# Reordering three helpers in the second attention of a two-layer transformer: the maxima's transfers, the stores of the next queries, and a LayerNorm step on GpSimd

## The chip, the cores and the metric

The kernel runs on one core of a Trainium2 chip. The metric is the device time of one execution in microseconds. Engines are called as in the profile: PE (TensorE), DVE (VectorE), ACT (ScalarE), POOL (GpSimd), SP (SyncE, which here only issues DMAs).

## What is computed

The input x has 16 batches of 128 tokens with 256 features. Four residual layers follow each other, each on the LayerNorm of x:

```python
x = x + xattn0(layernorm(x), ctx)                  # one head of 256, new keys joined to cached ones
x = x + moe(layernorm(x))                          # 16 experts, top 2, and 2 shared experts
x = x + xattn1(layernorm(x), ctx)                  # 16 query heads, 4 key heads, head size 16
x = x + ternary_ffn(layernorm(x))                  # 256 -> 1024 -> 256, silu(up) * gate
```

The third one is the "second attention" of this document. Its queries and keys are indexed by feature (T = 256 positions), a head has only 16 values, and it runs for 16 batches:

```python
q, k, v = Wq @ xn + bq, Wk @ ctx + bk, Wv @ ctx + bv      # per batch, heads of 16
q, k = rope(q), rope(k)
attn = softmax(q @ k.T / 4)                                # per head, 256 x 256
x = x + Wo @ (attn @ v) + bo
```

## The kernel before, in words

All five engines walk the same hand-made list `PIECES` (`front() + experts() + attention()`), and each engine does its own part of a piece, or nothing. A piece stands in the list once, so its place fixes its order in five queues at once, and each queue is strictly in order: an instruction that waits holds up everything behind it on its engine. Places in the list have no times; semaphores set those.

The second attention works through four groups (g = 0 to 3) of four batches. A group has eight steps (o = 0 to 7), a step is s = 8g + o, and a step has four quarters (n = 0 to 3; side[0] to side[3] are what `around` adds at the end of each quarter). The pieces of a quarter:

- `max`: PE multiplies queries with keys (L1128, 48 rows), DVE reduces the result to row maxima (L1886, tile M). Two PSUM tiles a quarter.
- `msplit`, `mt`, `stack`, once in two steps: DVE splits the maxima of 16 score tiles in two terms (L1894, L1896), PE transposes them (L1389), DVE copies them to `mrows` (L1904), and POOL issues two DMAs (L936) that lay them as two more rows under the queries. The wait for the copy to `mrows` is in `stack` on POOL.
- `st`: the scores with their maxima taken off (PE, L1128, 50 rows: the two more rows), three steps behind `max`. The first `st` of every second score tile waits for the DMAs of `stack`; ACT makes exp of them (L1075), `pv` multiplies with the values (PE), and ACT's `take` copies the result into U (L1087).
- `take` on SP, once in four tiles: four DMAs of the softmax sums (L782), then four of the numerators (L788).
- `inv`: DVE inverts the sums (L1909), SP stores them in DRAM (L794), waits until they have landed, and loads them four times, broadcast (L799). `nd`: POOL waits for these and multiplies twice (L928). `o1`: PE applies Wo (four matmuls), waiting for each half of `nd`; `o1s`: DVE adds to acc and takes LayerNorm statistics (L1916, L1472, L1477).
- `rows4`: POOL makes 1/sqrt(var + eps) (`normalise`, L835 and L837), DVE normalises (L1485). `xt4` (PE, L1140) and the FFN of the group follow in steps 15 and 16, and 23 and 24, where `pauses(s)` is true and no `st` runs.
- `q1`, `q1r`: PE projects the queries of the next group, DVE adds rope (L1873), and DVE or POOL splits them in three bf16 terms (`split_queries`, L569 to L579, on POOL for all batches but 0, 1 and 3). SP's own part `q1` was tied to the piece `q1r`: it waits for the split, stores it in `q_scratch` (L761), and after each second batch waits for the stores and issues six loads (L773) into the other query buffer, needed when the next group starts.
- `gather`: POOL issues eight indirect DMAs (L911) for two pairs of batches; `combine` on DVE (L1851) uses them in the next group's second step.

PSUM tiles of `max`, `q1`, `mt` and `o1` go round three banks, `st` round four. The places in the list before the change, for a group g with a next one (q1 and q1r for batch t to t + 3, n the second pair of the group before):

| piece | place before | place after |
|---|---|---|
| stack | every second step, end of n = 2, after side[2] | the same step, in n = 1 right after mt |
| q1 t, q1r t, q1 t+1, q1r t+1 | o3 s1, o3 s2, o3 s3, o4 s0 | o3 s0, o3 s1, o3 s2, o3 s3 |
| q1 t+2, q1r t+2, q1 t+3, q1r t+3 | o4 s1, o4 s2, o4 s3, o5 s0 | o4 s2, o4 s3, o5 s0, o5 s1 |
| SP's stores and loads of queries | with q1r | o5 s3 (two), o6 s1 (two) |
| nd, o1, o1s (second pair) | o5 s1, o6 s1, o6 s2 | o4 s3, o5 s2, o5 s3 |
| rows4 | o6 s3 | o6 s0 |
| eight gathers | o5 s3 | o6 s2 |

`inv` of the second pair stays at o4 s1.

Of the kernel before, what the change touches and what calls it, by code (L numbers as in the profile page):

```python
# [21 lines left out]
NG = B // GB  # L22
# [36 lines left out]
LATE = SHARED_FIRST + PAIRS  # L59
# [37 lines left out]
STEPS = NG * SPG  # L97


def pauses(s):  # L100

    g, o = divmod(s, SPG)
    return o == SPG - 1 and 1 <= g <= NG - 2 or o == 0 and 2 <= g <= NG - 1


def scores():

    at, t = [], 0
    for s in range(STEPS + 2):
        room = 0 if pauses(s) else STEPS if s > STEPS else min(2, max(0, s - 2 - t))  # L110
        at.append(list(range(t, min(t + room, STEPS))))
        t += len(at[-1])
    return at
# [34 lines left out]
def experts():  # L148

    among = {0: [("turned",), ("total",)], 1: [("starts",), ("keys", 0)], 2: [("blocks",), ("rowsin",)], 3: [("ct", 1)], 4: [("abs", 0)], 5: [("wsum", 0)], 6: [("ct", 2), ("tails",)],  # L150
             7: [("pos",)], 18: [("raw", 1)], 20: [("abs", 1), ("ct", 3)], 22: [("wsum", 1)], 30: [("raw", 2)]}
    for k in range(QUARTERS):
        among[12 + 2 * k] = [("quant", 0, k)] + among.get(12 + 2 * k, [])
        among[24 + 2 * k] = [("quant", 1, k)] + among.get(24 + 2 * k, [])
    among[LATE - 1] = [("gather", 0), ("abs", 2)]
    among[LATE] = [("wsum", 2)]
    among[LATE + 2] = [("combine", 0), ("combine", 1), ("rows2", 0), ("gather", 1)]
    among[LATE + 3] = [("q1", 0), ("q1", 1), ("q1r", 0), ("q1r", 1)]
    among[LATE + 4] = [("combine", 2), ("combine", 3), ("rows2", 1)]
    p = [("xt2", 3), ("route", 3), ("gates", 3), ("rank", 3), ("hidden", 0), ("split", 0), ("spot", 3),  # L160
         ("hidden", 1), ("split", 1), ("raw", 0), ("scatter", 8), ("high", 8)]
    p += [("scatter", t) for t in range(9, B)] + [("ct", 0)]
    for i in range(len(UNITS)):
        p += [("down", i)]
        if i + 2 < len(UNITS):
            p += [("hidden", i + 2)]
        p += [("evict", i)]
        if i + 2 < len(UNITS):
            p += [("split", i + 2)]
        p += among.get(i, [])  # L170
    p += [("q1", 2), ("q1", 3), ("q1r", 2), ("q1r", 3), ("gather", 2), ("gather", 3)]
    return p


def around(s):


    g, o = divmod(s, SPG)
    side = [[], [], [], []]
    if g == 0 and o in (2, 3):  # L180
        for k in range(2):
            side[2 + k] += [("quant", 2, 2 * (o - 2) + k)]
    if g + 1 < NG:
        t = GB * (g + 1)
        if o == 1:
            for n in range(GB):
                side[n] += [("combine", t + n)]
            side[2] += [("rows2", t // 2)]
        if o == 2:
            side[0] += [("rows2", t // 2 + 1)]  # L190
        if o == 3:
            side[0] += [("keys", g + 1)]
            side[1] += [("q1", t)]
            side[2] += [("q1r", t)]
            side[3] += [("q1", t + 1)]
        if o == 4:
            side[0] += [("q1r", t + 1)]
            side[1] += [("q1", t + 2)]
            side[2] += [("q1r", t + 2)]
            side[3] += [("q1", t + 3)]  # L200
        if o == 5:
            side[0] += [("q1r", t + 3)]
            side[3] += [("gather", 2 * g + 4), ("gather", 2 * g + 5)] if g + 2 < NG else []
    if g:
        n = 2 * (g - 1)
        if o == 0:
            side[3] += [("inv", n)]
        if o == 1:
            side[3] += [("nd", n)]
        if o == 2 and g < NG:  # L210
            side[1] += [("o1", n)]
            side[2] += [("o1s", n)]
        if o == 4:
            side[1] += [("inv", n + 1)]
        if o == 5:
            side[1] += [("nd", n + 1)]
        if o == 6:
            side[1] += [("o1", n + 1)]
            side[2] += [("o1s", n + 1)]
            side[3] += [("rows4", g - 1)]  # L220
    if pauses(s):
        if o:
            e = EB * (g - 1)
            side[0] += [("xt4", g - 1)]
            side[1] += [("ffn", e)]
            side[2] += [("ffn", e + 1), ("prod", e), ("ffn", e + 2)]
            side[3] += [("prod", e + 1), ("ffn", e + 3), ("prod", e + 2)]
        else:
            e = EB * (g - 2)
            side[0] += [("ffn", e + 4), ("prod", e + 3), ("ffn", e + 5)]  # L230
            side[1] += [("prod", e + 4), ("ffn", e + 6), ("prod", e + 5)]
            side[2] += [("ffn", e + 7), ("prod", e + 6), ("prod", e + 7)]
            side[3] += [("down4", 2 * g - 4), ("down4", 2 * g - 3), ("down4s", g - 2)]
    return side


def attention():

    p, flushed, last = [], set(), -1
    for s, steps in enumerate(scores()):  # L240
        going, side = s < STEPS, around(s)
        tiles = [(t, k) for t in steps for k in range(4)]
        each = len(tiles) // 4
        for n in range(4):
            if n == 1 and s % 2 == 0 and 0 < s <= STEPS:
                p += [("mt", s // 2 - 1)]
            if going:
                p += [("max", KV * s + n)]
                if n == 3 and s % 2:
                    p += [("msplit", s // 2)]  # L250
            for t, k in tiles[each * n:each * n + each]:
                behind = t > 0 and t - 1 not in flushed
                if behind and k % 2 == 0:
                    p += [("pv", 2 * (t - 1) + k // 2)]
                p += [("st", 4 * t + k)]
                if behind and k == 2:
                    p += [("take", t - 1)]
                last = t
            if pauses(s) and n < 2 and last not in flushed:
                p += [("pv", 2 * last + n)]  # L260
                if n:
                    p += [("take", last)]
                    flushed.add(last)
            p += side[n]
            if n == 2 and s % 2 == 0 and 0 < s <= STEPS:
                p += [("stack", s // 2 - 1)]
    g, e = NG - 1, EB * (NG - 2)
    p += [("pv", 2 * STEPS - 2), ("pv", 2 * STEPS - 1), ("take", STEPS - 1), ("xt4", g - 1), ("ffn", e), ("ffn", e + 1), ("prod", e),
          ("ffn", e + 2), ("prod", e + 1), ("o1", 2 * g), ("o1s", 2 * g), ("inv", 2 * g + 1)]
    for n in range(e + 3, e + EB):  # L270
        p += [("ffn", n), ("prod", n - 1)]
    p += [("prod", e + EB - 1), ("nd", 2 * g + 1), ("down4", 2 * g - 2), ("o1", 2 * g + 1), ("down4", 2 * g - 1), ("o1s", 2 * g + 1),
          ("rows4", g), ("down4s", g - 1), ("xt4", g), ("ffn", e + EB)]
    for n in range(e + EB + 1, e + 2 * EB):
        p += [("ffn", n), ("prod", n - 1)]
    p += [("prod", e + 2 * EB - 1), ("down4", 2 * g), ("down4", 2 * g + 1), ("down4s", g)]
    return p


PIECES = front() + experts() + attention()  # L280

BANKS = 8
# [97 lines left out]
def build(nc, a):  # L380
    with ExitStack() as ctx:  # L381
# [9 lines left out]
        def part(region, at, size, dt=F32):  # L391
            v = region[:, at:at + size]
            return v if dt == F32 else v.bitcast(dt)
# [5 lines left out]
        raw = part(wqkvo, 0, 2048)  # L399
# [189 lines left out]
        def _(sp):  # L589
# [12 lines left out]
            def load_chunk(c):  # L602
                third, m = divmod(c, 3)
                experts = slice(third * ET, (third + 1) * ET)
                w = a[("wg", "wu", "w2")[m]][experts]
                if m == 2:
                    sp.dma_start(W_raw[:, experts, m, :], w.rearrange("e f d -> f e d")).then_inc(w_chunk[c], 16)
                else:
                    for d in range(DB):
                        sp.dma_start(W_raw[:, experts, m, d * F:(d + 1) * F],  # L610
                                     w[:, d * P:(d + 1) * P, :].rearrange("e p f -> p e f")).then_inc(w_chunk[c], 16)
# [190 lines left out]
            def down4(g):  # L802
                sp.wait_ge(*empty("down4", 2 * g + 1))
                sp.dma_start(a["out"][GB * g:GB * g + GB].rearrange("b s d -> s b d"), acc[:, GB * g:GB * g + GB, :]).then_inc(stored, 16)

            does = dict(at=at, split_keys=split_keys, rowsin=first_routed_rows, raw=load_raw, down=down, evict=evict, keys=keys, q1r=q1, take=take,
                        inv=inverses, down4s=down4)
            for what, *n in PIECES:
                if what in does:
# [1194 lines left out]
```

## Time and profile before

| | us |
|---|---|
| median of 3 runs | 753.95 (746.66 to 762.02) |
| the profiled execution | 750.07 |
| its span in the trace | 747.5 |
| second attention in the trace, about | 330 to 690 |

The profiled execution spends 2.6 us outside the span. Times below are microseconds from the start of the span. A row of a timeline reads: start, duration, engine, line, operation, output and inputs, count of merged instructions, and in brackets how long the engine sat idle before it and what ended that. A row of a window reads: stretch, its length, then for PE, PE's weight loads, DVE, ACT and POOL the busy time and the number of instructions, then the granted clock as a share of 2.4 GHz, the DMA engines' share and GB/s.

### The profile page before, as it was taken

The page shows a single profiled execution, that of the slowest core. Times are in us where ns is not written, and L with a number is a line of the kernel's source. Part 1 is how long each engine was busy: PE and PEld are TensorE (multiplying, and loading weights), DVE is VectorE, ACT ScalarE, POOL GpSimd, SP SyncE. Part 2 cuts the span into 40 slices and gives each one's busy share as a digit, 9 for nine tenths or more (in the row PEclk, how much of TensorE's full clock was granted, in tenths as well). Part 3 has the DMA queues.
Part 4 walks back from the last instruction along what each step waited for, and adds up shares of the span by engine and source line. Part 5 has one row for each costly group of instructions (what it writes and reads, how often), then busy time and mean ns, then how long its engine had stood idle before and what let it go on. Part 6 is the DMA issues. An engine that isn't in the chain of part 4 may idle for free. (4 is left out here: it accounts for less than half of the span.)

```text
span 747.5 us, 11853 instructions
## 1 busy us (share of the span) xinstructions
PE 550.5 (74%) x4251; PEld 321.5 (43%) x4251; DVE 472.4 (63%) x1077; ACT 323.9 (43%) x486; POOL 263.3 (35%) x325
## 2 busy tenths in 40 slices
PE   2599999857887587752477775778775888767887
PEld 1277778744566465430132232234231343222454
DVE  2478475575568675477875986655874766880442
ACT  1023564524435656100124643444662547757622
POOL 3003666875300000335356146523533141021423
PEclk9899999976979989775577879679896999989999
DMA  9960521443346868146036104610025201101100
GB/s 262 304 168 29 180 68 43 114 126 115 90 91 142 201 136 232 29 71 118 3 68 119 33 23 83 131 21 17 31 52 110 33 15 38 21 15 34 33 29 28
DMA packets 92796, 64.60 MB, mean 86 GB/s; under 512 B 44081, under 2 KB 86723, under 8 KB 91779
## 3 DMA queue, kind: packets, MB, share of 16 engines
q1 hardware_dynamic: 88643, 55.17, 30.7%
q0 software_dynamic: 4096, 8.69, 4.5%
q8 instruction: 34, 0.56, 0.3%
q14 instruction: 23, 0.19, 0.1%
HBM read 31.00 MB, written 20.19 MB: 68 GB/s over the span
## 5 line engine op out<-in xcount | busy, mean ns | idle before, releaser
L1886 DVE TENSOR_REDUCE M<-ps 128x2 f32<-128x512 f32 x256 | 163.6, 682 | 64.0 <-PE ps L1128 63.3
L1075 ACT ACTIVATE RW<-ps 128x1024 f32<-128x1024 f32 x128 | 128.0, 1025 | 170.7 <-PE ps L1128 170.5
L1128 PE MATMUL ps<-RS 128*128 128x128 f16 (+3 forms) x912 | 92.1, 260 | 24.9 <-issue 14.0
L1128 PEld LDWEIGHTS ps<-RS 128*128 128x128 f16 (+1 forms) x912 | 78.6, 126 | 38.7 <-issue 22.8
L1128 PE MATMUL ps<-RW,Vs 128*32 128x256 f32 x1024 | 80.8, 441 | 9.1 <-ACT wqkvo L1087 7.7
L1128 PE MATMUL ps<-RS,RW 48*128 48x256 bf16 (+1 forms) x448 | 56.1, 301 | 23.7 <-DVE M L1886 18.4
L911 POOL DMA_INDIRECT RW<-expert_scratch,pos x32 | 31.1, 972 | 112.5 <-DMA expert_scratch<-RS 103.5
L1128 PE MATMUL ps<-tmp,xrow 48*128 48x256 bf16 x256 | 32.1, 337 | 38.8 <-DVE M L1886 31.1
L953 POOL TENSOR_TENSOR RS<-RS,RW 128x512 f16<-128x512 f32 x32 | 36.6, 1156 | 62.5 <-ACT RW L1113 62.5
L1128 PE MATMUL ps<-RW,RS 50*128 50x512 bf16 (+1 forms) x224 | 43.7, 380 | 14.3 <-DMA RW<-mrows 6.3
L1128 PEld LDWEIGHTS ps<-RS,RW 48*128 48x128 bf16 (+1 forms) x448 | 30.0, 102 | 50.9 <-DVE M L1886 25.7
L1128 PEld LDWEIGHTS ps<-RW,Vs 128*32 128x32 f32 x1024 | 29.2, 120 | 42.6 <-issue 18.0
L1472 DVE BATCH_NORM_STATS2 stats<-acc 128x6 f32<-128x256 f32 x64 | 24.0, 417 | 22.9 <-DMA acc<-in_x 22.0
L1044 ACT ACTIVATE RS<-RS,fac 128x256 f16<-128x256 f32 x40 | 20.3, 507 | 41.9 <-DVE RS L1753 41.7
L1128 PE MATMUL ps<-xrow,tmp 50*128 50x512 bf16 x128 | 28.9, 457 | 12.4 <-DMA xrow<-mrows 11.2
L1128 PEld LDWEIGHTS ps<-tmp,xrow 48*128 48x128 bf16 x256 | 10.1, 102 | 62.4 <-DVE M L1886 39.9
L1128 PE MATMUL ps<-RS,tern_gate 128*128 128x512 f16 x128 | 32.9, 380 | 5.3 <-DVE RS L1939 5.2
L1128 PE MATMUL ps<-RS,tern_up 128*128 128x512 f16 x128 | 33.7, 387 | 3.8 <-DVE RS L1930 3.8
L898 POOL DMA_INDIRECT sorted_scratch<-xrow,spot x32 | 32.7, 1023 | 8.8 <-issue 8.8
L890 POOL TENSOR_TENSOR RW<-tmp,RW 128x768 f16<-128x768 f32 x18 | 30.4, 1704 | 9.5 <-ACT RW L1021 9.3
L1939 DVE SCALAR_TENSOR_TENSOR RS<-ps,ffn_c,RS 128x512 f32<-128x512 f32 x32 | 23.2, 743 | 15.5 <-PE ps L1128 12.7
L1128 PE MATMUL ps<-RS,wqkvo 128*128 128x512 f32 x64 | 30.8, 630 | 1.3 <-ACT RS L970 1.3
(244 smaller groups left out, 970.0 us busy)
## 6 DMA issues: line engine op xcount, KB each, us to landing
expert_scratch<-RS SPq DMA_DIRECT2D x24, 256.0 KB, 2.8
RW<-in_wg SPq DMA_DIRECT2D x6, 384.0 KB, 6.2
RW<-in_wu SPq DMA_DIRECT2D x6, 384.0 KB, 6.1
RW<-in_w SPq DMA_DIRECT2D x3, 768.0 KB, 7.3
q_scratch<-RS SPq DMA_DIRECT2D x12, 192.0 KB, 2.7
acc<-in_x SPq DMA_DIRECT2D x4, 512.0 KB, 7.7
RS<-in_ctxT SPq DMA_DIRECT2D x8, 256.0 KB, 4.5
RS<-in_ctx SPq DMA_DIRECT2D x4, 512.0 KB, 5.5
```

The source lines that it names most:

```text
L890: pool.tensor_tensor(W_parts[:, experts, m, 1, :], scaled[:, h, :, :], W_parts[:, experts, m, 0, :], ALU.subtract)\
L898: pool.indirect_dma_start(xs, bass.IndirectOffsetOnAxis(spot[:, n:n + 1], 0), rows[:, t, :], None)\
L911: pool.indirect_dma_start(yk[:, t % GB, k, :], None, ys, bass.IndirectOffsetOnAxis(pos[:, 2 * t + k:2 * t + k + 1], 0))\
L953: pool.tensor_tensor(hlo[:, e, :], h_sb[:, e % 2, :], hhi[:, e, :], ALU.subtract).then_inc(h_lo, 1)
L1044: act.activation(yhi[:, i % 2, :], y_sb[:, i % 2, :], ACT.Copy, scale=fac[:, 4:5]).then_inc(y_hi, 1)
L1075: act.activation(PT[:, k, :, :].rearrange("p i k -> p (i k)"), tile("st", n, 2), ACT.Exp, scale=float(HD) ** -0.5)\
L1128: return pe.matmul(out, lhsT, rhs, start=first, stop=last)
L1472: dve.bn_stats(stats[n % 2][:, t, :], acc[:, t, :]).then_inc(ln_stats[n % 2], 1)
L1886: dve.tensor_reduce(M[:, 2 * p + kv // 2, at:at + 2], tile("smax", 2 * n + i).rearrange("p (a b) -> p a b", a=2), AX.X, ALU.max).then_inc( ...
L1939: dve.scalar_tensor_tensor(out=h_sb[:, e % 2, :], in0=tile("gate4", n), scalar=ffn_c[:, 1:2], in1=s_sb[:, e % 2, :], op0=ALU.mult, op1=ALU ...
```

## The change

```diff
@@ experts()
-    among[LATE + 3] = [("q1", 0), ("q1", 1), ("q1r", 0), ("q1r", 1)]
+    among[LATE + 3] = [("q1", 0), ("q1", 1), ("q1r", 0), ("q1s", 0), ("q1r", 1), ("q1s", 1)]
...
-    p += [("q1", 2), ("q1", 3), ("q1r", 2), ("q1r", 3), ("gather", 2), ("gather", 3)]
+    p += [("q1", 2), ("q1", 3), ("q1r", 2), ("q1s", 2), ("q1r", 3), ("q1s", 3), ("gather", 2), ("gather", 3)]
@@ around(s)
         if o == 3:
             side[0] += [("keys", g + 1)]
-            side[1] += [("q1", t)]
-            side[2] += [("q1r", t)]
-            side[3] += [("q1", t + 1)]
+            side[0] += [("q1", t)]
+            side[1] += [("q1r", t)]
+            side[2] += [("q1", t + 1)]
+            side[3] += [("q1r", t + 1)]
         if o == 4:
-            side[0] += [("q1r", t + 1)]
-            side[1] += [("q1", t + 2)]
-            side[2] += [("q1r", t + 2)]
-            side[3] += [("q1", t + 3)]
+            side[2] += [("q1", t + 2)]
+            side[3] += [("q1r", t + 2)]
         if o == 5:
-            side[0] += [("q1r", t + 3)]
-            side[3] += [("gather", 2 * g + 4), ("gather", 2 * g + 5)] if g + 2 < NG else []
+            side[0] += [("q1", t + 3)]
+            side[1] += [("q1r", t + 3)]
+            side[3] += [("q1s", t), ("q1s", t + 1)]
+        if o == 6:
+            side[1] += [("q1s", t + 2), ("q1s", t + 3)]
+            side[2] += [("gather", 2 * g + 4), ("gather", 2 * g + 5)] if g + 2 < NG else []
...
         if o == 4:
             side[1] += [("inv", n + 1)]
+            side[3] += [("nd", n + 1)]
         if o == 5:
-            side[1] += [("nd", n + 1)]
+            side[2] += [("o1", n + 1)]
+            side[3] += [("o1s", n + 1)]
         if o == 6:
-            side[1] += [("o1", n + 1)]
-            side[2] += [("o1s", n + 1)]
-            side[3] += [("rows4", g - 1)]
+            side[0] += [("rows4", g - 1)]
@@ attention()
             if n == 1 and s % 2 == 0 and 0 < s <= STEPS:
-                p += [("mt", s // 2 - 1)]
+                p += [("mt", s // 2 - 1), ("stack", s // 2 - 1)]
...
             p += side[n]
-            if n == 2 and s % 2 == 0 and 0 < s <= STEPS:
-                p += [("stack", s // 2 - 1)]
@@ SP's table of pieces
-            does = dict(..., q1r=q1, take=take,
+            does = dict(..., q1s=q1, take=take,
```

## Rows read from the trace of the kernel before

**Rows 1.** The page: granted clock in 40 slices of 18.7 us

```profile
PEclk9899999976979989775577879679896999989999
```

**Rows 2.** Timeline of PE: the scores that waited for the maxima's DMAs

```profile
395.45 0.61 PE L1128 MATMUL ps<-xrow,tmp 50*128 50x512 bf16 x2 [4.08 <-DMA xrow<-mrows]
...
467.16 0.61 PE L1128 MATMUL ps<-RW,RS 50*128 50x512 bf16 x2 [6.09 <-DMA RW<-mrows]
...
569.77 0.61 PE L1128 MATMUL ps<-xrow,tmp 50*128 50x512 bf16 x2 [7.17 <-DMA xrow<-mrows]
```

**Rows 3.** Timeline of POOL around the second of these waits, and LayerNorm

```profile
457.84 0.73 POOL L569 TENSOR_TENSOR RS<-RS 128x256 f32<-128x256 f32 x1 [1.44 <-DVE RS L1873]
...
460.93 1.21 POOL L936 DMA_DIRECT2D RW<-mrows  x2
...
473.41 1.41 POOL L928 TENSOR_TENSOR RS<-RS 128x256 f32<-128x256 f32 x2 [8.03 <-DMA RS<-inv_scratch]
...
486.25 0.28 POOL L835 TENSOR_SCALAR var<-mv 128x4 f32<-128x4 f32 x1
```

**Rows 4.** Timeline of DVE: copy to mrows, normalising, the FFN's first products in groups 1, 2

```profile
453.52 0.22 DVE L1904 COPY mrows<-ps 64x128 bf16<-64x128 bf16 x1 [0.34 <-PE ps L1389]
...
487.70 1.38 DVE L1485 TENSOR_SCALAR RW<-acc,mv,rstd 128x256 f32<-128x256 f32 x4 [4.45 <-POOL rstd L837]
...
496.95 0.74 DVE L1939 SCALAR_TENSOR_TENSOR RS<-ps,ffn_c,RS 128x512 f32<-128x512 f32 x1
...
594.03 0.74 DVE L1939 SCALAR_TENSOR_TENSOR RS<-ps,ffn_c,RS 128x512 f32<-128x512 f32 x1
```

**Rows 5.** Timeline of SP's DMA issues, groups 1 and 3

```profile
449.47 2.48 SPq L782 DMA_DIRECT2D zero<-wqkvo  x4
...
459.83 2.90 SPq L773 DMA_DIRECT2D xrow<-q_scratch  x6
...
643.02 2.48 SPq L782 DMA_DIRECT2D zero<-wqkvo  x4
```

**Rows 6.** Windows: a steady stretch, and the stretch after the second wait

```profile
406.00:425.00 19.00, 13.49 (x169) 5.45 (x169) 17.24 (x32) 13.80 (x16) 2.25 (x4) 1.00 0.23 47
467.00:477.00 10.00, 8.96 (x65) 2.98 (x65) 6.25 (x11) 4.93 (x6) 3.12 (x4) 0.50 0.45 107
```

**Rows 7.** Timeline of PE: first products of half steps, at three paces

```profile
409.15 0.39 PE L1128 MATMUL ps<-tmp,xrow 48*128 48x256 bf16 x4 [0.65 <-DVE M L1886]
412.15 0.40 PE L1128 MATMUL ps<-tmp,xrow 48*128 48x256 bf16 x4 [0.65 <-DVE M L1886]
...
442.77 0.40 PE L1128 MATMUL ps<-RS,RW 48*128 48x256 bf16 x4 [0.86 <-DVE M L1886]
...
455.27 0.40 PE L1128 MATMUL ps<-RS,RW 48*128 48x256 bf16 x4 [0.19 <-DVE M L1886]
459.68 0.40 PE L1128 MATMUL ps<-RS,RW 48*128 48x256 bf16 x4 [0.19 <-DVE M L1886]
...
469.06 0.61 PE L1128 MATMUL ps<-RS,RW 48*128 48x256 bf16 x4 [0.44 <-DVE M L1886]
473.38 0.61 PE L1128 MATMUL ps<-RS,RW 48*128 48x256 bf16 x4 [0.44 <-DVE M L1886]
```

**Rows 8.** Timeline of PE: the FFN's transposes, groups 1 and 2

```profile
488.25 2.21 PE L1140 MATMUL ps<-ident,RW 128*128 128x128 f32 x8 [4.00 <-DVE RW L1485]
...
586.91 1.99 PE L1140 MATMUL ps<-ident,RW 128*128 128x128 f32 x8
```

**Rows 9.** Timelines of PE and POOL, group 3: the last o1 inside the steps

```profile
653.64 0.38 PE L1128 MATMUL ps<-RS,RW 48*128 48x256 bf16 x4
...
658.03 1.29 PE L1128 MATMUL ps<-RS,wo 128*128 128x256 f32 x4 [0.28 <-POOL RS L928]
...
657.16 1.40 POOL L928 TENSOR_TENSOR RS<-RS 128x256 f32<-128x256 f32 x2 [9.95 <-DMA RS<-inv_scratch]
```

**Rows 10.** Timeline of POOL: the fourth stack, step 8

```profile
417.59 1.18 POOL L936 DMA_DIRECT2D xrow<-mrows  x2 [10.52 <-DVE mrows L1904]
```

More of the change, by code:

```diff
@@ L804, in down4 @@
                 sp.dma_start(a["out"][GB * g:GB * g + GB].rearrange("b s d -> s b d"), acc[:, GB * g:GB * g + GB, :]).then_inc(stored, 16)
-            does = dict(at=at, split_keys=split_keys, rowsin=first_routed_rows, raw=load_raw, down=down, evict=evict, keys=keys, q1r=q1, take=take,
+            does = dict(at=at, split_keys=split_keys, rowsin=first_routed_rows, raw=load_raw, down=down, evict=evict, keys=keys, q1s=q1, take=take,
                         inv=inverses, down4s=down4)
```

## The prediction

> **What bounds the kernel now.** I read the page first: the slices of granted clock [rows 1] fall again and again from the second quarter of the span on, and that stretch is the second attention. I then read what PE waits for there, and PE's timeline around the longest waits. In steady steps PE and DVE take turns: from one half step to the next it is 3.00 us (409.15 to 412.15 [rows 7]), of which four maxima take DVE most, and a window of such steps has DVE busy 17.24 of 19.00 us at a granted clock of 1.00, the 2.4 GHz level [rows 6]. There nothing of this change can help. What it can help are gaps. Three times, once in each of groups 0, 1 and 2, the first score product of step 5 waits for the two DMAs of the maxima: 4.08, 6.09 and 7.17 us [rows 2]. Once, in group 1, the FFN's transposes wait 4.00 us [rows 8], because DVE waits 4.45 us for 1/sqrt(var + eps) [rows 4], which POOL makes only at 486.25 [rows 3]. After the second of the three waits the granted clock is 0.50, the 1.2 GHz level, for ten microseconds [rows 6]; a half step then takes 4.32 us instead of 3.00 (469.06 to 473.38 [rows 7]).
>
> Why are the DMAs late? In group 1 mrows is ready at 453.74 [rows 4] but POOL issues at 460.93 [rows 3], with no idle time before it: two splits of queries stand ahead of it in POOL's queue, of 3.1 us each (457.84 to 460.93). Then the transfer lands only at about 467 [rows 2], as SP's six loads of queries started at 459.83 [rows 5] and share the DMA engines with it.
>
> **Stack at n = 1, fewer splits ahead of it.** Nothing is added; two DMAs (1.21 us of issue [rows 3]) go ahead of one split and side work. In the new order only the split of batch t + 1 stands before it. That split now follows DVE's rope at the end of step 3. That step's second half starts at 442.77 + 4.4 = 447.2 in the new order [rows 7], the rope stands near its end, at 450 to 451, and with 3.2 us on POOL the split ends at about 454.3, 0.6 us after mrows is ready, so the DMAs are issued by 455.6 and, with SP's loads no longer there, need until 458.5, taking 3 us for landing. The score product wants them at about 460.8 (the half step at 459.68 plus 1.1 us of pv). All three waits should go, with 2 us to spare. A landing of 6 us as now would bring back about 1 us each.
>
> **What each wait gives back.** Not its full length: DVE's rope of batch t + 3 (0.87 us) hid in it and now takes its own time. On the other side the slow clock goes: ten microseconds hold 2.3 half steps, and at 3.00 instead of 4.32 each that is 3.0 us. Group 0: 4.1 + 3.0 - 0.9 = 6.2 us.
> The Trainium skill, "TensorE: Matmul & The Clock Gate", section "What's actually happening", says that the throttled clock is the default and activity releases it; the rows above agree, at 0.50 after each of these waits.
>
> **Group 1, counted anew** from the half step at 442.77 [rows 7] to the FFN's transposes at 488.25 [rows 8], 45.5 us now. Eight half steps of 3.00 are 24.0; step 15's first product and pv are 1.5. Each of the four batches of queries adds 1.4 us (half steps with one take 4.41, 455.27 to 459.68 [rows 7]): 5.6. Two mt and the inversion add 0.9, o1 with its sum and statistics 2.0, DVE's normalising 1.0 of its 1.38 us [rows 4]. Sum 35.0, a gain of 10.5. This holds LayerNorm's 4.00 us: rows4 on POOL now stands ahead of the gathers, which took most of 473.41 to 486.25 [rows 3]. After the transposes group 1 is also slower up to the FFN's first product on DVE: 8.7 us from 488.25 to 496.95, against 7.1 in group 2, without that wait, from 586.91 to 594.03 [rows 4, 8]: 1.5 us. Together 12.0.
>
> **Group 2** has no gathers and no LayerNorm wait [rows 8]. The same stretch, 101.5 us later, runs from 544.3 to 586.91, 42.6 us. At 35.0 the gain is 7.6.
>
> **The gathers**, about 10 us of POOL, move behind a stack. In group 0 they now start some 1.3 us after that step's mrows and end at about the time when the stack of step 8 is wanted (417.59, after 10.52 us of idle POOL [rows 10]). In group 1 they run beside the pause, where POOL's first FFN work comes some 8 us after the transposes. I cost both at nothing; if they end 2 us late, 1 us each comes back.
>
> **SP's stores and loads of queries** go behind `inv`, so `inv` no longer waits behind the loads that start at 459.83 [rows 5]; nd, which now waits 8.03 us for the broadcast and starts at 473.41 [rows 3], should start by 464.5. The queries' own transfers come some 5 us later and still have over 20 us before the next group reads them. Nothing.
>
> **o1 of the second pair, three quarters earlier.** This is the price. PE meets it at o5 s2 and stands still until `nd` is done, with all scores and maxima of two more steps behind it. Group 3 has no queries, so nothing of the chain ahead of it changes there: SP starts on the sums at 643.02 [rows 5], nd starts at 657.16, and its first half is done 0.70 us later at 657.86, 14.8 us in all. PE would be at the new place at about 653.7 (after the product at 653.64 [rows 9]). So PE waits 4.2 us in place of 0.28. Whether the clock then falls, as after 4.08 us, costs up to 3.0 us; I take 2, since it falls soon after in the kernel before anyway. Bounds 3 and 7, taken 6.0. In groups 1 and 2 the queries' rope stretches the quarters: PE gets to o1 at 442.77 + 4.4 + 4.4 + 3.4 + 4.4 + 4.4 + 1.8 = 465.6, and the sums, begun about 0.9 us later than 449.47 [rows 5] with the same 14.8 us, are there at 465.2. That is level. Bounds 0 and 5 each (2 us of wait, 3 of clock), taken 0.5 each.
> The Trainium skill, "DMA: Bandwidth & Descriptors", section "Issuing engines are not separate DMA queues", says that DMAs from any engine interleave on the same 16 DMA engines. The slow landing in rows 2 agrees. It speaks against a full gain: numerators, queries and maxima still meet. If it brought back a landing of 6 us in two groups, the sum would be some 2 to 8 us smaller; this is in the second rival below.
>
> **Sum.** -6.2 - 12.0 - 7.6 + 6.0 + 1.0 = -18.8. Against the profiled execution: 750.07 - 18.8 = 731.3. Its time is 3.9 us below the median of the runs; from that the same sum gives 735.2. I take 733.
>
> **Rivals.**
> 1. *o1 waits in three groups.* If the inverse's store, its wait and the broadcast take 2 to 3 us more than I think in groups 1 and 2, PE stands there as well, and the clock falls: 2 x (2.5 + 3.0) less my 1.0 is 10 us. 743. For it: the two times above are level. Against it: SP's queue is free.
> 2. *The maxima still come late*, by landing or by POOL (a split ends later than I count): half of the first three waits stays with its clock, some 9 us. 742. For it: landing took 6 us once. Against it: the margin of 2 us and the loads' new place.
> 3. *More than the sum:* the wait in group 3 costs only its 4 us and is partly made up, and the clock stays up through the FFN's start. 724.
> 4. *The clock, slower than before.* PE gets several short waits at o1 in place of one long one, and the clock stays at 1.2 GHz between them. Each microsecond at the low level costs 0.31 (1 - 3.00/4.32 [rows 7]). The place is steps 12 to 24, where the stretch takes about 100 us at full clock: all of it low is +44 us, 777. It turns to slower from 60 us of additional low clock. For it: the clock falls in one or another slice already [rows 1]. Against it: it stays up in steady steps with 0.65 us of idle PE per half step [rows 6, 7].
> 5. *It does not do what it says:* the stack gets no earlier as POOL is never free at n = 1. Then only LayerNorm and inv gain, less o1: about 750. Rows 3 and 4 speak against it.
>
> **How the numbers follow.** Forecast 0.60, rival 1 0.15, rival 2 0.10, rival 3 0.09, rival 4 0.02, rival 5 0.04. The range reaches from rival 3 past rivals 1 and 2: 722 to 748. Two per cent, about what a measurement of this kernel can tell from no change, is 15 us, so faster means under 739. Of the forecast's 0.60 some 0.53 lies there, with rival 3 and a share of 0.1 of rivals 1 and 2: 0.72. Slower 0.03, the rest 0.25.
>
> **What would show it.** In the profile after: no waits for mrows over 1 us; stack on POOL within 2 us of mrows; loads from q_scratch after inv; steps 11 to 14 in 35 us in groups 1 and 2; gathers after rows4; no wait of DVE for rstd over 1 us; a wait of PE for POOL L928 of about 4 us in group 3 and under 1 us in groups 1 and 2. The prediction is wrong if waits for L928 sum to over 10 us, if a wait for mrows stays, or if the clock falls elsewhere as much as it rises here.

## The result, and the profile after

The changed kernel takes 763.65 us (median of 4 runs, 759.17 to 767.18) against 751.44 us for the kernel before in the same comparison: ratio 1.016, interval 1.012 to 1.021. It is slower by about 12 us. Forecast were 733 us, a range of 722 to 748, and a chance of 0.03 for slower. The profiled execution took 767.18 us, with a span of 765.4. Ratios and their intervals leave out executions over 1.5% above the fastest of the same kernel (slow ones), medians and ranges hold them all.

The transfers of the maxima and LayerNorm came out as forecast. Three lines of the list of PE's waits over steps 1 to 31 of the changed kernel (360 to 705 us), and the one for DMAs: who waited for whom, then the total in us, the number of waits and the longest.

```profile
PE ps L1129 <- DVE RS L1874: 27.3, 12, 5.0
PE ps L1129 <- DVE acc L1917: 8.3, 6, 2.3
PE ps L1129 <- POOL RS L929: 4.2, 1, 4.2
PE ps L1129 <- DMA xrow<-mrows: 0.7, 1, 0.7
```

(Lines of the changed kernel are one higher than before: L1129 is the helper for matmuls, L1874 DVE's rope, L1917 DVE's sum behind o1, L929 nd.) The three waits of [rows 2], 17.3 us, are down to one of 0.73. In their place PE waits 27.3 us for DVE's rope, in twelve waits; the kernel before had 6.3 us in five such waits, and 4.2 more ahead of mt. Where this happens is seen in PE's timeline of group 1, from step 11 to the FFN's transposes, which answers to [rows 7, 8]:

```profile
444.36 0.40 PE L1129 MATMUL ps<-RS,RW 48*128 48x256 bf16 x4 [0.86 <-DVE M L1887]
444.69 1.07 PE L1129 MATMUL ps<-RW,Vs 128*32 128x256 f32 x16
445.69 0.39 PE L1129 MATMUL ps<-RW,RS 50*128 50x512 bf16 x2
446.01 0.70 PE L1129 MATMUL ps<-RS,wq 128*128 128x256 f32 x2
446.55 0.59 PE L1129 MATMUL ps<-RS,wq1r 128*128 128x256 f32 x2
447.07 0.39 PE L1129 MATMUL ps<-RS,RW 48*128 48x256 bf16 x4
447.30 0.38 PE L1129 MATMUL ps<-RW,RS 50*128 50x512 bf16 x2
449.63 0.39 PE L1129 MATMUL ps<-RS,RW 48*128 48x256 bf16 x4 [1.95 <-DVE RS L1874]
...
460.95 0.61 PE L1129 MATMUL ps<-RS,RW 48*128 48x256 bf16 x4 [0.44 <-DVE M L1887]
...
467.82 0.50 PE L1129 MATMUL ps<-RS,RW 48*128 48x256 bf16 x4 [1.95 <-DVE RS L1874]
...
474.62 0.48 PE L1129 MATMUL ps<-RS,RW 48*128 48x256 bf16 x4 [1.95 <-DVE RS L1874]
...
477.43 1.50 PE L1129 MATMUL ps<-RS,wo 128*128 128x256 f32 x4
...
481.74 0.61 PE L1129 MATMUL ps<-RS,RW 48*128 48x256 bf16 x4 [2.27 <-DVE acc L1917]
...
493.22 1.97 PE L1141 MATMUL ps<-ident,RW 128*128 128x128 f32 x8
```

and in DVE's timeline of the same place:

```profile
447.50 1.29 DVE L1887 TENSOR_REDUCE M<-ps 128x2 f32<-128x512 f32 x2 [1.44 <-PE ps L1129]
448.71 0.87 DVE L1874 SCALAR_TENSOR_TENSOR RS<-ps,bq,rope 128x256 f32<-128x256 f32 x2
450.06 1.29 DVE L1887 TENSOR_REDUCE M<-ps 128x2 f32<-128x512 f32 x2 [0.48 <-PE ps L1129]
```

Read the two together. Quarters are counted from 0, and pv stands in the even ones. q1, `max` and mt go round the same three PSUM banks. q1 (446.01) takes one, the two maxima of the next quarter (447.07) the other two, and the quarter after that needs q1's bank again. It is free when DVE's rope is done, and the rope stands behind two reductions in DVE's queue (447.50 to 448.71, then 0.87 us). PE has only one short pair of scores (447.30) in between, since the pv of this half step ran before q1. So PE idles 1.95 us, and DVE, drained, idles 1.44 us while PE gets through its even quarter. In the old order q1 stood at the end of an odd quarter; behind it came an even quarter with its 1.07 us of pv, and PE's wait was 0.8 us. The kernel before, the same step:

```profile
446.50 1.07 PE L1128 MATMUL ps<-RW,Vs 128*32 128x256 f32 x16
...
448.72 0.39 PE L1128 MATMUL ps<-RS,RW 48*128 48x256 bf16 x4 [0.83 <-DVE RS L1873]
```

A half step with queries took 4.41 us before [rows 7]. Now it takes 5.27 (444.36 to 449.63) at the high clock and 6.87 and 6.80 further on, since the granted clock falls too. PE reaches o1 33.1 us after step 11 began (444.36 to 477.43), where 22.8 were counted, and the FFN's transposes after 48.9 us (to 493.22), where 35.0 were counted. Two windows of the changed kernel, group 1 from step 11 to the FFN's transposes, and the stretch behind the wait for L929 in group 3:

```profile
444.00:493.00 49.00, 36.69 (x266) 13.93 (x266) 30.09 (x62) 18.88 (x21) 20.73 (x33) 0.71 0.37 78
```

```profile
669.00:683.00 14.00, 11.11 (x67) 3.86 (x67) 8.91 (x23) 3.88 (x4) 3.38 (x6) 0.50 0.01 1
```

In the kernel before the stretch of group 1 had a mean granted clock of 0.81 in 46 us, in spite of its waits of 6 and 4 us:

```profile
442.00:488.00 46.00, 29.21 (x266) 11.97 (x266) 29.19 (x58) 18.98 (x22) 24.42 (x36) 0.81 0.47 98
```

In group 3 PE waits for the first half of nd at o1, and then for DVE's sum behind o1, which frees o1's bank (PE's timeline, answers to [rows 9]):

```profile
669.30 2.05 PE L1129 MATMUL ps<-RS,wo 128*128 128x256 f32 x4 [4.22 <-POOL RS L929]
...
674.37 0.61 PE L1129 MATMUL ps<-RS,RW 48*128 48x256 bf16 x4 [2.06 <-DVE acc L1917]
```

SP and POOL did what was asked of them. SP's issues and POOL's work in group 1 (answering to [rows 3, 5]): the inverse is stored and broadcast before the queries' stores, nd comes at 470.95 with no wait, 6.5 us later than the 464.5 of the prediction, but PE reaches o1 later still; and rows4 precedes the gathers.

```profile
461.88 0.34 SPq L795 DMA_DIRECT2D inv_scratch<-zero  x1
463.36 3.31 SPq L800 DMA_DIRECT2D RS<-inv_scratch  x4
466.80 0.91 SPq L762 DMA_DIRECT2D q_scratch<-RS  x2
```

```profile
460.09 1.21 POOL L937 DMA_DIRECT2D RW<-mrows  x2 [0.20 <-issue]
...
470.95 1.41 POOL L929 TENSOR_TENSOR RS<-RS 128x256 f32<-128x256 f32 x2
...
482.84 0.24 POOL L836 TENSOR_SCALAR var<-mv 128x4 f32<-128x4 f32 x1 [5.06 <-DVE mv L1478]
...
487.62 1.07 POOL L912 DMA_INDIRECT RW<-expert_scratch,pos  x1 [0.30 <-issue]
```

DVE waited 0.33 us for 1/sqrt(var + eps) instead of 4.45 [rows 4].

### The profile page after: what moved, and what is told of

Read it like the earlier page. It is cut to its first block and busy times, and to the rows that moved or that the text cites. A ratio compares the mean times of both kernels' runs of the same rounds, so it can differ in the third digit from the quotient of the medians.

```text
span 765.4 us, 11853 instructions
## 1 busy us (share of the span) xinstructions
PE 565.9 (74%) x4251; PEld 325.0 (42%) x4251; DVE 470.7 (61%) x1077; ACT 325.5 (43%) x486; POOL 264.0 (34%) x325
## 5 line engine op out<-in xcount | busy, mean ns | idle before, releaser
L1129 PE MATMUL ps<-RS 128*128 128x128 f16 (+3 forms) x912 | 90.4, 257 | 25.1 <-issue 14.0
L1129 PEld LDWEIGHTS ps<-RS 128*128 128x128 f16 (+1 forms) x912 | 77.4, 124 | 38.6 <-issue 23.2
L1129 PE MATMUL ps<-RW,Vs 128*32 128x256 f32 x1024 | 86.4, 466 | 8.6 <-ACT wqkvo L1088 6.9
L1129 PE MATMUL ps<-RS,RW 48*128 48x256 bf16 (+1 forms) x448 | 58.9, 313 | 30.8 <-DVE M L1887 16.0
L1129 PE MATMUL ps<-tmp,xrow 48*128 48x256 bf16 x256 | 32.0, 336 | 54.4 <-DVE M L1887 30.6
L1129 PEld LDWEIGHTS ps<-RS,RW 48*128 48x128 bf16 (+1 forms) x448 | 30.6, 105 | 60.8 <-issue 19.7
L1129 PE MATMUL ps<-RW,RS 50*128 50x512 bf16 (+1 forms) x224 | 45.6, 396 | 8.3 <-DVE RS L1724 2.5
L1129 PEld LDWEIGHTS ps<-RW,Vs 128*32 128x32 f32 x1024 | 30.3, 124 | 43.8 <-issue 21.5
L1129 PEld LDWEIGHTS ps<-tmp,xrow 48*128 48x128 bf16 x256 | 9.4, 100 | 79.5 <-DVE M L1887 34.0
L1129 PE MATMUL ps<-RS,tern_gate 128*128 128x512 f16 x128 | 33.8, 387 | 5.3 <-DVE RS L1940 5.2
L1129 PE MATMUL ps<-RS,tern_up 128*128 128x512 f16 x128 | 33.8, 388 | 3.8 <-DVE RS L1931 3.8
L899 POOL DMA_INDIRECT sorted_scratch<-xrow,spot x32 | 32.8, 1024 | 8.8 <-issue 8.6
L1129 PE MATMUL ps<-RS,wqkvo 128*128 128x512 f32 x64 | 33.2, 670 | 1.3 <-ACT RS L971 1.3
L570 POOL TENSOR_TENSOR RS<-RS 128x256 f32<-128x256 f32 x13 | 9.4, 724 | 71.2 <-DVE RS L1874 71.2
```

The source lines that it names most:

```text
L570: eng.tensor_tensor(q_rot[:, j, :], qr[:, 0, j % 2, :], qr[:, 1, j % 2, :], ALU.add).then_inc(q_step[j % 2], 1)
L899: pool.indirect_dma_start(xs, bass.IndirectOffsetOnAxis(spot[:, n:n + 1], 0), rows[:, t, :], None)\
L1129: return pe.matmul(out, lhsT, rhs, start=first, stop=last)
```

## The experiments

Theory A was formed from these rows: q1 and o1, moved to the ends of even quarters, make PE wait for a bank. Its first rival, B, was that transfers and POOL's order lose the time. All times are medians; "before" is the kernel before in the same comparison.

**e1: the stack alone, on the kernel before.**

```diff
-                p += [("mt", s // 2 - 1)]
+                p += [("mt", s // 2 - 1), ("stack", s // 2 - 1)]
...
-            if n == 2 and s % 2 == 0 and 0 < s <= STEPS:
-                p += [("stack", s // 2 - 1)]
```

> The kernel before with one part of the change: the stack piece (POOL's DMAs of the maxima) right behind mt at n = 1. Theory A (the change loses its gain because q1 and o1 now stand in even quarters, behind pv, so that the next product waits for their bank): the three waits for mrows (4.1, 6.1, 7.2 us) go or shrink below 1 us, queries keep their pace of 4.4 to 4.7 us per half step, and the time falls by 10 to 17 us, to 735 to 742. Theory B (the loss comes from DMAs and POOL's order, with the earlier stack a part of it): no gain over 5 us, a wait for mrows or another wait of POOL stays.

Measured: 749.11 us, ratio 1.000 (0.995 to 1.004). PE's three waits for mrows at step 5 are gone. But no time was won. In group 0 the next stack, of step 6, now stands behind the eight gathers (first at 393.86, stack at 403.75), and PE waits 5.04 us for it in step 7. PE's timeline in groups 0 and 1:

```profile
407.52 0.61 PE L1126 MATMUL ps<-xrow,tmp 50*128 50x512 bf16 x2 [5.04 <-DMA xrow<-mrows]
...
474.34 2.04 PE L1126 MATMUL ps<-RS,wo 128*128 128x256 f32 x4 [5.39 <-POOL RS L926]
...
488.30 2.21 PE L1138 MATMUL ps<-ident,RW 128*128 128x128 f32 x8 [6.21 <-DVE RW L1483]
```

In group 1 PE, now earlier, stands before o1 for 5.39 us, since `inv` on SP is still behind the queries' loads, and then for LayerNorm for 6.21 instead of 4.00 us. The wait was handed on along the chain. Theory A's number for this run was wrong, and B's time right. But B's reason was not: the stack made no transfer slower; waits that had been hidden under the old ones came out.

**e2: q1 and q1r back in their old quarters, on the changed kernel.**

```diff
-            side[0] += [("q1", t)]
-            side[1] += [("q1r", t)]
-            side[2] += [("q1", t + 1)]
-            side[3] += [("q1r", t + 1)]
+            side[1] += [("q1", t)]
+            side[2] += [("q1r", t)]
+            side[3] += [("q1", t + 1)]
...
```

> The changed kernel with q1 and q1r of the next queries back in their old quarters (q1 at the end of n = 1 and 3, DVE's rope in n = 2 and 0), all else as changed, SP's stores and loads behind inv too. Theory A: PE's waits for DVE's rope fall from 2 us to under 1 us each and the time by 20 to 30 us, to 733 to 743 against 764. Theory B: within 6 us of the changed kernel.

Measured: 743.82 us (four runs: 730.29, 742.95, 744.69, 748.21), 20 us below the changed kernel by the medians; before 750.52. The four spread too widely for a ratio, and the size of the gain is not settled by e2 (15 to 33 us by its single runs); e13 below, the same but for the gathers one quarter later, took 736.07. PE's waits for the rope over steps 1 to 31 fell from 27.3 to 8.6 us in eight waits, the longest of them 3.1.

**e3: only q1 and q1r moved, on the kernel before** (the inverse edit of e2; SP's part stays with q1r).

> The kernel before with only q1 and q1r moved one quarter earlier or kept at o4 s2 to o5 s1 as in the change; SP's part stays with q1r and the stack stays behind n = 2. Theory A: half steps with queries take 5.5 to 6.8 us instead of 4.4 to 4.7, PE waits about 2 us for DVE's rope twelve times, and the time rises by 12 to 22 us, to 764 to 774. Theory B: within 5 us of before.

Measured: 766.37 us, ratio 1.022 (1.017 to 1.027): 16 us slower. PE waited 27.1 us for the rope in twelve waits, about as in the changed kernel. The move alone makes a loss of that size, although two of the three waits for mrows are gone here too (4.7 us are left of 17.3).

**e4: nd, o1, o1s and rows4 of the second pair back in their old places, on the changed kernel,** with the gathers behind rows4.

```diff
         if o == 4:
             side[1] += [("inv", n + 1)]
-            side[3] += [("nd", n + 1)]
         if o == 5:
-            side[2] += [("o1", n + 1)]
-            side[3] += [("o1s", n + 1)]
+            side[1] += [("nd", n + 1)]
         if o == 6:
-            side[0] += [("rows4", g - 1)]
+            side[1] += [("o1", n + 1)]
+            side[2] += [("o1s", n + 1)]
+            side[3] += [("rows4", g - 1)]
+    if o == 6 and g + 2 < NG:
+        side[3] += [("gather", 2 * g + 4), ("gather", 2 * g + 5)]
```

> The changed kernel with nd, o1, o1s and rows4 of the second pair back in their old places, the gathers behind rows4 (end of n = 3 of o6). Theory A: only the o1 part goes: the 4.2 us wait for L929 in group 3 and the two waits of 2.3 us for DVE's sum, with their clock, 8 to 13 us in all, to 751 to 756; the rope's waits of 2 us stay. Theory B (o1's early place is the main loss): down to before or below it, 740 to 750.

Measured: 751.18 us, ratio 1.002 (0.998 to 1.007), some 11 us better than the changed kernel by the ratios. The waits for the rope stayed (27.5 us in twelve).

**e5: both back.** Stack, SP's order and LayerNorm's order as changed; q1 and o1 in their old quarters (e4 with e2's edit).

> Stack at n = 1, SP's query transfers behind inv, rows4 before the gathers; q1, q1r, nd, o1 and o1s all in their old quarters. Theory A (bank waits in even quarters, plus o1 too early in group 3, ate the gain): no wait over 1 us for mrows, for L928 or for rstd; the time falls by the 24 to 26 us that the prediction counted before o1's price: 724 to 732 with the kernel before at 751. Theory C (a wait removed here is only handed to the next one in the chain, as the stack alone did): 738 to 750.

Measured: 730.38 us, ratio 0.975 (0.969 to 0.981), 19 us below before by the ratio. No wait over 1 us for L929's counterpart or rstd is left, and 1.3 us for mrows. Between e4 and e5 only q1 and q1r differ: 20.5 us by the ratios. Group 1 from the first product of step 11 to the FFN's transposes now takes 33.1 us, against 35.0 counted and 48.9 in the changed kernel (PE's timeline):

```profile
441.65 0.40 PE L1130 MATMUL ps<-RS,RW 48*128 48x256 bf16 x4 [0.86 <-DVE M L1888]
...
474.74 1.78 PE L1142 MATMUL ps<-ident,RW 128*128 128x128 f32 x8
```

**e8: SP's order alone, on the kernel before,** with the q1s entries in `experts()` as in the change.

```diff
...
+            side[3] += [("q1s", t), ("q1s", t + 1)]
+        if o == 6:
+            side[1] += [("q1s", t + 2), ("q1s", t + 3)]
...
-            does = dict(..., q1r=q1, take=take,
+            does = dict(..., q1s=q1, take=take,
```

> The kernel before with only SP's stores and loads of queries moved behind inv. POOL's order and all places of PE and DVE as before. Both theories: the waits for mrows shrink in groups 1 and 2 to the part that POOL's queue makes (issue at 461, landing 2.2 us instead of 6: waits of 2 to 4 us instead of 6.1 and 7.2), stay at 4 us in group 0; nd starts by 466. Time 3 to 12 us below before: 739 to 748. If landing was not slowed by the query loads, no change.

Measured: 739.23 us, ratio 0.985 (0.977 to 0.993). The second of the waits of [rows 2] is halved, from 6.09 us; the third falls from 7.17 to 3.20, and the first does not fall (4.08, now 4.89):

```profile
468.67 0.61 PE L1131 MATMUL ps<-RW,RS 50*128 50x512 bf16 x2 [2.90 <-DMA RW<-mrows]
```

The two DMAs of that stack landed in 2.3 us instead of 4.4 to 5.6. nd starts at 470.03, where 466 was expected, but this trace also runs 4.7 us later at this place (copy to mrows at 458.21 instead of 453.52). The Trainium skill, "DMA: Bandwidth & Descriptors", section "Issuing engines are not separate DMA queues", has DMAs of all engines interleave on the same 16 DMA engines; taking SP's loads away from POOL's transfer agrees with that.

**e9: stack and SP's order together** (e8 with e1's edit).

> Stack at n = 1 and SP's query transfers behind inv, rows4 and gathers in their old order, q1 and o1 in their old quarters. Theory A: no wait for mrows, none over 1 us for L928; LayerNorm's wait of 4 to 6 us in group 1 stays. 20 us below before, less 0 to 4: 731 to 737, and 4 to 7 us above e5. Theory C: 740 to 750.

Measured: 734.26 us, ratio 0.977 (0.970 to 0.983). LayerNorm's wait of 3.8 us is still there; A had no wait for mrows, but two of 1.7 and 2.5 us are left in group 0. The time lies between e8 and e5 as A has it, but the intervals touch. So the stack gives nothing alone and at most a few microseconds behind SP's order.

**e6: the changed kernel, DVE's rope ahead of the maxima.** Nothing of PE, SP or ACT moves, and POOL's own queue keeps its order.

```diff
+            early = [x for x in side[n] if x[0] == "q1r"]
+            side[n] = [x for x in side[n] if x[0] != "q1r"]
+            p += early
             if going:
                 p += [("max", KV * s + n)]
```

> The changed kernel, with DVE's and POOL's part of q1r put ahead of the maxima of its quarter instead of behind. q1, o1 and all transfers stay as changed. Theory A (PE waits because the rope that frees q1's bank stands behind two maxima on DVE, and nothing of PE's covers it): the waits for the rope shrink from 1.95 us by 0.5 to 1 us each, or turn into waits for the first maximum of about 1.1 us; the time falls by 6 to 14 us, to 750 to 758. Theory D (it is the place of q1's own matmuls, not its bank): within 4 us of the changed kernel's 764.

Measured: 745.55 us, ratio 0.985 (0.976 to 0.994; the four runs lie between 735.16 and 747.48), 18 us below the changed kernel by the medians and 23 by the ratios. More came back than A expected.

**e14: the same on e4,** so against e5 only the quarters of q1 differ.

> e4 (q1 and q1r at the changed places, o1 at its old ones; 751) with DVE's and POOL's part of q1r ahead of the maxima of its quarter. The other kernel of this pair is e5 (730), which has q1 back in odd quarters. Theory A: the price of q1's new quarters, 21 us, is the wait for q1's bank behind two maxima, and most of it goes with the order on DVE alone: 731 to 740. Theory D (the place of q1's matmuls costs as such): 745 to 752.

Measured: 727.07 us, ratio 0.969 (0.966 to 0.972): 25 us below e4, more than A expected, and as fast as e5 or faster (the intervals touch). PE's timeline in group 1, DVE's of the same place, and the window of that stretch:

```profile
441.69 0.40 PE L1133 MATMUL ps<-RS,RW 48*128 48x256 bf16 x4 [1.11 <-DVE M L1891]
...
446.12 0.40 PE L1133 MATMUL ps<-RS,RW 48*128 48x256 bf16 x4 [1.11 <-DVE M L1891]
```

```profile
444.51 0.87 DVE L1878 SCALAR_TENSOR_TENSOR RS<-ps,bq,rope 128x256 f32<-128x256 f32 x2 [1.12 <-PE ps L1133]
445.30 1.28 DVE L1891 TENSOR_REDUCE M<-ps 128x2 f32<-128x512 f32 x2
```

```profile
441.00:487.00 46.00, 35.22 (x316) 15.18 (x317) 36.84 (x72) 24.79 (x31) 27.89 (x39) 1.00 0.48 99
```

The rope now starts as soon as q1 is there, PE's idle time is 1.11 instead of 1.95 us, a half step takes 4.43 us, and the granted clock is 1.00 over the stretch, against 0.71 in the changed kernel. Over steps 1 to 31 PE's waits for the rope are gone (27.5 us in e4), while those for the maxima rise from 36.0 to 47.1 us: some 16 us less idle time. The rest of the 25 fits the higher clock (e4 has 0.84 from 447 to 490), but no run takes the two apart. The place of q1's matmuls was harmless: the place of the rope in DVE's queue, with that of q1, made the loss.

**e10 to e13: o1.** e10 is e5 with o1 early, but at the end of an odd quarter. e11 is e5 with the changed places of nd, o1, o1s and rows4 in groups 1 and 2 alone, e12 in group 3 alone, e13 in all three.

```diff
-            side[3] += [("nd", n + 1)]
-        if o == 5:
+            side[3] += [("nd", n + 1)] if g < NG - 1 else []
+        if o == 5 and g < NG - 1:
             side[2] += [("o1", n + 1)]
             side[3] += [("o1s", n + 1)]
...
```

> e5 with the second pair's o1 early as in the change but one quarter later, at the end of an odd quarter: nd o4 s3, o1 o5 s3, o1s o6 s0, rows4 o6 s1. Against e2, which has o1 at the end of an even quarter and lies 13 us above e5. Theory A (place in an even quarter costs in groups 1 and 2, the chain of the sums in group 3): PE's waits for DVE's sum fall from 2.3 to 2.7 us to about 0.7 in groups 1 and 2, the wait for L928 in group 3 from 4.2 to about 2.7; 2 to 9 us above e5, 732 to 740. Theory E (it is only the chain of the sums in group 3): the same 10 to 13 us less 1.5, so 740 to 743.

> e5 with nd, o1, o1s and rows4 of the second pair at the changed places (o1 at o5 s2, end of an even quarter) in groups 1 and 2 alone, group 3 as in e5. Theory A: no wait for L928; two waits for DVE's sum of 2.3 to 2.7 us; 3 to 8 us above e5, 733 to 739. Theory E: within 2 us of e5, 728 to 733.

> The complement of e11: e5 with nd, o1, o1s and rows4 of the second pair at the changed places in group 3 alone. Theory E (o1's price is paid in group 3, where PE stands before the chain of the sums and its clock falls behind it): one wait of about 4.2 us for L928, the clock at 1.2 GHz behind it, and 9 to 14 us above e5's 730, 739 to 744. If the price came only with the places in all groups together, under 5 us above e5.

> e5 with nd, o1, o1s and rows4 of the second pair at the changed places in all three groups: e11 and e12 together (and e2, but for the gathers, one quarter later). If the prices add up, e11's 0 and e12's 1 us make it 730 to 734. If e2's 744 was no chance, 738 to 744: the early o1 then costs 10 us only as a whole, or e11 and e12 lie on the low side of the noise.

| kernel | o1 early in | median us | ratio to before |
|---|---|---|---|
| e5 | none | 730.38 | 0.975 (0.969 to 0.981) |
| e11 | groups 1, 2 | 730.53 | 0.972 (0.967 to 0.977) |
| e12 | group 3 | 731.78 | 0.976 (0.971 to 0.980) |
| e13 | 1, 2, 3 | 736.07 | 0.982 (0.978 to 0.986) |
| e10 | 1, 2, 3, one quarter later | 739.50 | 0.986 (0.981 to 0.992) |

By the medians e11 speaks against A for o1 and e12 against Theory E, which had 9 us at the least: neither lies clearly above e5. e13, with both, lies 5 to 6 us above e5 by the ratios (which leave about 5 us either way), above e11 clearly; with e12 its interval touches. e10, a quarter later, is no better than e13, and its wait in group 3 is 3.8 us, where A had 2.7.

The traces divide the price. The time between copies to mrows, one profiled execution each, in us:

| kernel | o1 early in | group 1, 5th to 8th | group 2, 9th to 12th | group 3, 14th to 16th |
|---|---|---|---|---|
| e5 | none | 57.6 | 61.7 | 27.6 |
| e11 | groups 1, 2 | 62.4 | 63.5 | 28.1 |
| e12 | group 3 | 57.7 | 60.1 | 35.6 |
| e13 | 1, 2, 3 | 62.6 | 62.3 | 35.3 |

Each stretch is longer where o1 is early in its group and nowhere else: by 7 to 8 us in group 3, by 5 in group 1 and by 1 to 3 in group 2. In group 3 e12 has its wait for nd, 4.6 us, and the clock behind it; the windows of e5 and of e12:

```profile
615.00:655.00 40.00, 28.75 (x343) 11.41 (x343) 30.06 (x61) 27.35 (x32) 6.31 (x10) 1.00 0.12 21
```

```profile
615.00:655.00 40.00, 27.45 (x269) 10.37 (x269) 26.20 (x55) 21.53 (x26) 6.32 (x10) 0.79 0.10 18
```

In groups 1 and 2 e11 has no wait for nd, but three waits of up to 2.5 us for DVE's sum (5.4 us), and in group 1 the clock stands at 0.83 (437 to 483 us) against 1.00 in e5 (438 to 484). So the mechanisms of both A and E are in the traces. Why the sum of the stretches, 13 us, is more than the 6 of the ratios is not shown; single executions differ in stretches that the edits leave alone, as the first copy to mrows, which comes between 357.5 and 364.8 us.

## Why the prediction was wrong

Beside the three helpers of the title the change also moves q1, q1r, nd, o1 and o1s, and the loss comes from these.

**The parts that were costed at a gain came out, without the moves of q1 and o1.** The table has the time between copies to mrows, from DVE's timelines (the changed kernel's and e5's rows for group 1 are below it). Expected are the prediction's 6.2, 12.0 and 7.6 us.

| stretch | before | e5 | changed | expected gain | gain in e5 | gain in changed |
|---|---|---|---|---|---|---|
| group 0, 2nd to 4th copy | 34.9 | 29.9 | 34.3 | 6.2 | 5.0 | 0.6 |
| group 1, 5th to 8th | 71.8 | 57.6 | 73.3 | 12.0 | 14.2 | -1.5 |
| group 2, 9th to 12th | 68.6 | 61.7 | 76.6 | 7.6 | 6.9 | -7.9 |

```profile
437.10 0.21 DVE L1905 COPY mrows<-ps 64x128 bf16<-64x128 bf16 x1
...
510.36 0.22 DVE L1905 COPY mrows<-ps 64x128 bf16<-64x128 bf16 x1 [1.79 <-PE ps L1390]
```

```profile
434.33 0.21 DVE L1906 COPY mrows<-ps 64x128 bf16<-64x128 bf16 x1
...
491.90 0.21 DVE L1906 COPY mrows<-ps 64x128 bf16<-64x128 bf16 x1 [1.78 <-PE ps L1391]
```

Together 26.1 us in e5 against 25.8 expected, in one execution, the fastest of e5. By the ratios e5 gains 19 us (15 to 23), so the terms for the waits for mrows, the clock behind them, the hidden rope and LayerNorm were about right in sum, or some 7 us too high. In group 0 some of the 5.0 us is chance: e11, e12 and e13 have the same order there and take 32.4 to 32.8 us. Within the sum one weight was misleading. The prediction booked the gain under the stack, and SP's order, whose own price it set at nothing, only as a help to it; by e1 and e8 the stack alone gives nothing and SP's order alone 11 to 13 us. The lateness of `inv` was hidden under the wait for mrows, as e1 shows.

**The step that failed** is in the count for group 1: "Each of the four batches of queries adds 1.4 us". That pace was read from rows of the old order, with q1 at the end of odd quarters, and used for the new one. The count of even and odd quarters was in the table of places, and that only even quarters hold pv was in the rows, but the shift by one quarter was given no price, and the release of q1's bank, behind two maxima in DVE's queue, stands nowhere in the sum. The half steps with queries took 5.3 to 7.3 us instead of 4.4. That cost 20.5 us (e4 against e5), 16 us when made on the kernel before (e3), and DVE's order alone gave 25 us back (e14 against e4). Where the old quarters were kept, the same count held: 33.1 us in e5 for the 35.0.

**o1's price** was foreseen at 6.0 us for group 3 and 1.0 for the others. The wait in group 3 is 4.22 us against 4.2 foreseen, and the clock behind it did fall: 0.50 for 14 us. In the traces group 3 pays 7 to 8 us, so that term was right in kind and nearly in size. Groups 1 and 2 were mis-sized: no wait for nd came, as foreseen, but the bank of o1 was left out as that of q1 was, and PE waits for DVE's sum (8.3 us in six waits in the changed kernel, 3.6 before); their stretches are some 6.5 us longer in e11 than in e5, for 1.0 in the sum. By whole times the early o1 costs 6 us (e13 against e5) or 11 (the changed kernel against e4), each give or take 5, around the 7.0 in the sum.

**The rivals.** The slower one was rival 4, at 0.02: several short waits of PE that hold the clock down. Its consequence was seen (granted clock 0.71 instead of 0.81 in group 1's stretch), but the short waits were those for the rope and not those at o1, and most of the loss at the high clock is the waits as such (5.27 against 4.41 us a half step). Of the signs that the prediction named for being wrong one came: the clock fell elsewhere by more than it rose here (mean granted clock 0.848 against 0.867 in the profiled executions). Rivals 1 to 3 and 5 did not come: PE waits for nd in one group only, no maxima are late, there is no more gain, and the stack does end its wait.

By the ratios the sum is -19 for the gains (e5), +20.5 for q1's place (e4 against e5) and +11 for o1 (the changed kernel against e4), which is the +12 measured; each term is taken on top of the one before, so it must close. Taken apart, with o1's 6 us from e13, it is about +7. The 5 us between are within what these intervals can tell, so it is open whether the two prices grow together.

## What to carry to other kernels

When work on a shared ring of buffers is moved by one slot, price the release as well as the work: look up which instruction frees the buffer, what stands ahead of it in its own queue, and what the engine that needs the buffer has to do meanwhile. A pace read in one phase of an alternating pattern holds for that phase only. And ask of each wait that is removed what the next one in the chain was hidden under: here the earlier stack was worth nothing until SP's queue was put in order (and at most a few us then), while SP's order was worth 11 to 13 us by itself.

## What the runs showed of the hardware

The granted clock answered to short waits too. With PE idle 1.95 to 2.42 us in each half step with queries, the window from 444 to 493 of the changed kernel stands at 0.71, though its longest wait is 2.42 us. In e14, with 1.11 us per half step at the same place, the window from 441 to 487 stands at 1.00, the 2.4 GHz level. The Trainium skill, "TensorE: Matmul & The Clock Gate", section "What's actually happening", says that activity releases the throttle; both stretches agree. Of a loss like this one, part is the wait and part the clock behind it: a half step took 5.27 us at the high clock and 6.8 to 6.9 us in the mixed stretch, of the same instructions.

The fastest version of this study is e14, at 0.969 of the kernel before (e5, at 0.975, is not clearly slower): stack, SP's order and LayerNorm's order as changed, o1 where it was, and the rope ahead of the maxima.
